# Residuals behind the next step's sums, keys transposed ahead of x, and a shorter router block

## The edit

Within a unit, VectorE makes a unit's two sums before the previous unit's residual, and TensorE transposes ek and m of unit u+2 ahead of x of unit u. GpSimd makes the scales of a group's first norm ahead of the quotient, and VectorE uses them one unit later, behind its scan. The W1 magnitudes are spread over other units, four of them behind the first stage. The second norm's statistics of tiles 13 to 15 come from VectorE (14 and 15 straight from PSUM banks of their own). The choice of two experts counts, for each expert, the logits that beat it; ties are settled by "greater or equal" for earlier experts, in three small comparisons. The exponential is started before that count, the wide copy of the weights is made in two halves, and GpSimd's norms of tiles 10 to 15 wait for it, the values for the lists are made around the first rounds, where the W1 scale was made before; that scale moves to rounds 3 to 7. The diff, cut to its core:

```diff
...
 SCALES1 = {2: 2, 5: 3, 9: 4}
+SHIFTS1 = {0: 1, 3: 2, 6: 3, 10: 4}
 ROWS_IN = {0: (2, 3), 1: (4, 5), 3: (6,), 4: (7,), 5: (8, 9), 6: (10,), 7: (11,), 8: (12,), 9: (13,),
            12: (14,), 13: (15,)}
 SCALES2 = {7: 0, 13: 1, 17: 2}
-NORMS2 = {7: (0,), 8: (1,), 13: (2,), 14: (3,), 15: (4, 5), 17: (6,), 18: (7,), 19: (8, 9)}
-SUMS = range(8, 16)
+NORMS2 = {8: (0,), 9: (1,), 14: (2,), 15: (3,), 16: (4,), 17: (5,), 18: (6,), 19: (7,)}
+SUMS = (10, 11, 14, 15)
+EDGE2 = (0, 2, 6, 10, 13, 16)
...
-        PX, PR, PL = 4, [5, 6], 7
+        PX, PL = 4, 7
+        PR = [5, 6] * (TT // 2 - 1) + [3, 0]
...
+            sp.dma_start(w1_raw[:, :, :], w1_v[:, 0]).then_inc(s_w1, 16)
             sp.wait_ge(s_m, FIRST[5] - RING)
             sp.dma_start(c_sb[:, FIRST[4] - RING:FIRST[5] - RING, :], rows_of(c_v, FIRST[4], FIRST[5])).then_inc(s_c[5], 16)
-            sp.dma_start(w1_raw[:, :, :], w1_v[:, 0]).then_inc(s_w1, 16)
...
-                if t >= 2:
+                if 2 <= t < FIRST[NG - 1]:
                     pe.wait_ge(s_x1, t - 1)
                 for k in range(CT):
-                    last = nc.tensor.transpose(ps[:, PR[t % 2], k * P:(k + 1) * P], x1t[:, g % 2, k, part_t], ident)
+                    last = nc.tensor.transpose(ps[:, PR[t], k * P:(k + 1) * P], x1t[:, g % 2, k, part_t], ident)
...
-                xt(u)
                 if u + 2 < UNITS:
                     kv(u + 2)
+                xt(u)
...
-            top_everywhere(1, 0, PW)
-            pe.wait_ge(b_wide, 1)
             for i in range(TT // Q):
+                if i % (TT // Q // 2) == 0:
+                    pe.wait_ge(b_wide, i // (TT // Q // 2) + 1)
                 last = nc.tensor.transpose(ps[:, 0, i * P:(i + 1) * P], prob_x[:, i, :], ident)
             last.then_inc(b_lanes, 1)
             for r in range(ROUNDS):
                 pe.wait_ge(b_spot, r + 1)
                 nc.tensor.matmul(ps[:, PC, 0:LANES], group16[:, :], spot[:, :], start=True, stop=True).then_inc(b_lane_n, 1)
+                if r == 3:
+                    top_everywhere(1, 0, PW)
...
                 act.wait_ge(s_row, t + 1)
-                nc.scalar.activation(x_sb[:, t, :], ps[:, PR[t % 2], :], ACT.Copy, accum_out=sum2[:, t:t + 1]).then_inc(s_x1, 1)
+                if t >= FIRST[NG - 1]:
+                    act.wait_ge(s_bn2, t - EDGE2[NG - 1] + 1)
+                nc.scalar.activation(x_sb[:, t, :], ps[:, PR[t], :], ACT.Copy, accum_out=sum2[:, t:t + 1]).then_inc(s_x1, 1)
...
-            for t in rows_out(UNITS - 1):
-                take_rows(t)
-                sum_squares(t)
-            for t in tiles_of(NG - 1):
-                take_rows(t)
+            take_rows(TT - 3)
+            take_rows(TT - 2)
             router_copy(1)
-
+            take_rows(TT - 1)
+            w1_half_row(len(SUMS))
             act.wait_ge(b_shift, 1)
-            nc.scalar.activation(pex[:, :, :], lg[:, :, :], ACT.Exp).then_inc(b_exp, 1)
+            nc.scalar.activation(pex[:, :, :], pex[:, :, :], ACT.Exp).then_inc(b_exp, 1)
+            for j in range(len(SUMS) + 1, 2 * CT):
+                w1_half_row(j)
...
-                some = slice(FIRST[g], FIRST[g + 1])
+                some = slice(EDGE2[g], EDGE2[g + 1])
                 if g < NG - 1:
-                    pool.wait_ge(s_sq2, FIRST[g + 1])
+                    pool.wait_ge(s_sq2, EDGE2[g + 1])
                     hold(pool, "pool")
                     nc.gpsimd.tensor_scalar(var2[:, some], sq2[:, some], 1.0 / D, EPS, ALU.mult, ALU.add).then_inc(s_var2, 1)
                 else:
-                    pool.wait_ge(s_mv2, FIRST[g + 1] - FIRST[g])
+                    pool.wait_ge(s_mv2, EDGE2[g + 1] - EDGE2[g])
                     hold(pool, "pool")
-                    nc.gpsimd.tensor_scalar(neg2[:, some], mv2[:, :, 0], -1.0, None, ALU.mult).then_inc(s_neg2, 1)
                     nc.gpsimd.tensor_scalar(var2[:, some], mv2[:, :, 1], EPS, None, ALU.add).then_inc(s_var2, 1)
                 pool.wait_ge(s_var2, g + 1)
                 nc.gpsimd.tensor_tensor(r2_all[:, some], var2[:, some], mhalf[:, some], ALU.pow).then_inc(s_r2, 1)
+                if g == NG - 1:
+                    nc.gpsimd.tensor_scalar(neg2[:, some], mv2[:, :, 0], -1.0, None, ALU.mult).then_inc(s_neg2, 1)
...
-                quotient(u)
                 if u in SCALES1:
                     scales1(SCALES1[u])
+                quotient(u)
...
+            norm2(8)
             scales2(NG - 2)
+            norm2(9)
             scales2(NG - 1)
...
-            for t in range(FIRST[NG - 2], TT):
+            pool.wait_ge(b_wide, 2)
+            for t in range(10, TT):
                 norm2(t)
             for g in range(NG):
...
-                if u == 0:
-                    shifts1(1)
+                if u in SHIFTS1:
+                    shifts1(SHIFTS1[u])
                 for t in STATS.get(u, ()):
                     moments(t)
                 set_starts(u)
                 for t in STATS.get(u, ()):
                     gather_moments(t)
+                sums(u)
                 if u > 0:
                     residual(u - 1)
-                sums(u)
                 if u == 0:
                     dve.wait_ge(setup_p, 1)
                     nc.vector.tensor_copy(wg_mean[:, :], ps[:, PL, 0:E]).then_inc(setup_p, 1)
                     dve.wait_ge(setup_p, 2)
                     nc.vector.tensor_tensor(wg_c[:, :, :], wg_raw[:, :, :], wg_mean[:, :].unsqueeze(1).to_broadcast([P, CT, E]),
                                             ALU.subtract).then_inc(setup_d, 1)
-                if u in SCALES1:
-                    shifts1(SCALES1[u])
             residual(UNITS - 1)
+            for i, t in enumerate(range(EDGE2[NG - 1], TT)):
+                if t < FIRST[NG - 1]:
+                    dve.wait_ge(s_x1, t + 1)
+                    nc.vector.bn_stats(bn2[:, i, :], x_sb[:, t, :]).then_inc(s_bn2, 1)
+                else:
+                    dve.wait_ge(s_row, t + 1)
+                    nc.vector.bn_stats(bn2[:, i, :], ps[:, PR[t], :]).then_inc(s_bn2, 1)
+            for i in range(TT - EDGE2[NG - 1]):
+                dve.wait_ge(s_bn2, i + 1)
+                nc.vector.bn_aggr(mv2[:, i, :], bn2[:, i, :]).then_inc(s_mv2, 1)
...
-            dve.wait_ge(c_w1sum, START + 2 * CT)
-            nc.vector.tensor_reduce(wtop[:, 0:1], wmax[:, 0, :], AX.X, ALU.max).then_inc(c_wtop, 1)
-            for i, t in enumerate(tiles_of(NG - 1)):
-                dve.wait_ge(s_x1, t + 1)
-                nc.vector.bn_stats(bn2[:, i, :], x_sb[:, t, :]).then_inc(s_bn2, 1)
-            for i, t in enumerate(tiles_of(NG - 1)):
-                dve.wait_ge(s_bn2, i + 1)
-                nc.vector.bn_aggr(mv2[:, i, :], bn2[:, i, :]).then_inc(s_mv2, 1)
...
-            dve.wait_ge(s_r2, NG - 1)
             dve.wait_ge(s_ltt, 2)
+            dve.wait_ge(s_r2, 1)
+            step(nc.vector.tensor_tensor(lg[:, 0:SPT, :], routed[:, 0, 0:SPT],
+                                         r2_all[:, 0:SPT].unsqueeze(2).to_broadcast([P, SPT, E]), ALU.mult))
+            dve.wait_ge(s_r2, NG)
             step(nc.vector.tensor_tensor(lg[:, SPT:inner, :].rearrange("p (q b) e -> p q b e", b=CT), routed[:, 1:NG - 1],
                                          r2_all[:, SPT:inner].rearrange("p (q b) -> p q b", b=CT).unsqueeze(3)
                                          .to_broadcast([P, NG - 2, CT, E]), ALU.mult))
-            step(nc.vector.tensor_tensor(lg[:, 0:SPT, :], routed[:, 0, 0:SPT],
-                                         r2_all[:, 0:SPT].unsqueeze(2).to_broadcast([P, SPT, E]), ALU.mult))
-            dve.wait_ge(s_r2, NG)
             step(nc.vector.tensor_tensor(lg[:, inner:TT, :], routed[:, 0, edge:CT],
                                          r2_all[:, inner:TT].unsqueeze(2).to_broadcast([P, SPT, E]), ALU.mult))
             step(nc.vector.tensor_tensor(lg[:, :, :], lg[:, :, :], bg_b[:, :].unsqueeze(1).to_broadcast([P, TT, E]), ALU.add))
+            step(nc.vector.tensor_reduce(lmax[:, :], lg[:, :, :], AX.X, ALU.max))
+            nc.vector.tensor_tensor(pex[:, :, :], lg[:, :, :], over_experts(lmax[:, :]), ALU.subtract).then_inc(b_shift, 1)
 
             mine = lg[:, :, :].unsqueeze(3).to_broadcast([P, TT, E, E])
             theirs = lg[:, :, :].unsqueeze(2).to_broadcast([P, TT, E, E])
             b4 = beats[:, :, :].rearrange("p t (e j) -> p t e j", e=E)
-            t4 = ties[:, :, :].rearrange("p t (e j) -> p t e j", e=E)
             step(nc.vector.tensor_tensor(b4, theirs, mine, ALU.is_gt))
-            step(nc.vector.tensor_tensor(t4, theirs, mine, ALU.is_equal))
-            step(nc.vector.tensor_tensor(ties[:, :, :], ties[:, :, :],
-                                         cst[:, C_TIE:C_TIE + E * E].unsqueeze(1).to_broadcast([P, TT, E * E]), ALU.mult))
-            step(nc.vector.tensor_tensor(beats[:, :, :], beats[:, :, :], ties[:, :, :], ALU.add))
-            step(nc.vector.tensor_reduce(assigned[:, :, :], b4, AX.X, ALU.add))
```

(99 more changed lines are left out.)

## What the kernel has to compute

```python
def _wkv(time_decay, time_first, k, v):          # per batch and channel, over 256 positions
    def step(carry, kv_t):
        aa, bb, pp = carry
        kt, vt = kv_t
        ww = u + kt
        q = jnp.maximum(pp, ww)
        e1 = jnp.exp(pp - q)
        e2 = jnp.exp(ww - q)
        y_t = (e1 * aa + e2 * vt) / (e1 * bb + e2)
        ...
def _L0_ffn_ref(x, Wg, bg, W1, W2):              # 2048 tokens, 4 experts, 512 tokens an expert
    logits = flat_x @ Wg + bg
    top_vals, top_idx = jax.lax.top_k(logits, TOPK)
    ...
    probs = jax.nn.softmax(sparse, axis=-1)
    for i in range(E):
        assigned = (top_idx == i).any(axis=-1)
        score = jnp.where(assigned, probs[:, i], -jnp.inf)
        sel_p, sel_idx = jax.lax.top_k(score, capacity)
        ...
        h = jax.nn.gelu(tok @ W1[i], approximate=False)
        y = h @ W2[i] * p
        out = out.at[sel_idx].add(y)
...
x = x + jnp.tanh(g_xattn[0]) * wkv(layernorm(x), ctx)
x = x + jnp.tanh(g_ffn[0]) * ffn(layernorm(x))
```

## The kernel as it stood

| what | value |
|---|---|
| median of 3 runs | 517.32 us (517.28 to 517.64) |
| profiled execution | 517.26 us |
| its span | 515.5 us |
| TensorE busy | 423.9 us (82%) |
| VectorE busy | 321.2 us (62%) |
| ScalarE busy | 252.1 us (49%) |
| GpSimd busy | 113.2 us (22%) |
| up product, L613, 768 matmuls | 166.4 us, 379 ns each |
| down product, L628, 768 matmuls | 167.4 us, 379 ns each |
| scans, L981, 20 | 37.1 us, 1856 ns each |

### One profiled run, no edit

One profiled execution on the slowest core, in us unless ns is written; L12 is line 12 of the kernel. 1 busy time (PEld: TensorE's weight loads), 2 busy tenths in 40 slices (PEclk: granted clock), 3 DMA queues, 4 the chain that ended last, 5 costly groups with the idle time before them and its releaser, 6 DMA issues.

```text
span 515.5 us, 7235 instructions
## 1 busy us (share of the span) xinstructions
PE 423.9 (82%) x2012; PEld 203.5 (39%) x2012; DVE 321.2 (62%) x609; ACT 252.1 (49%) x377; POOL 113.2 (22%) x118
## 2 busy tenths in 40 slices
PE   0665758771017999999999999999999999999992
PEld 0442434340003444444444444444444544444440
DVE  4977979967874999328278825547951826772000
ACT  3624659992461555776155479235567715550000
POOL 1735543755003100312100040210022110000211
PEclk9998779886557999999999999999999999999997
DMA  7827311148902250663800092750038111000221
GB/s 226 333 81 279 130 41 44 40 179 306 330 0 83 81 245 0 222 208 79 293 15 1 5 370 52 236 151 0 1 131 297 20 22 20 0 0 2 27 36 20
DMA packets 24691, 59.31 MB, mean 115 GB/s; under 512 B 3040, under 2 KB 3040, under 8 KB 22624
## 3 DMA queue, kind: packets, MB, share of 16 engines
q1 hardware_dynamic: 19072, 50.69, 26.6%
q0 software_dynamic: 3584, 8.39, 8.1%
q10 hardware_dynamic: 2016, 0.02, 0.2%
HBM read 46.51 MB, written 12.58 MB: 115 GB/s over the span
## 4 chain that ended last, share of the span: by engine, by line
PE 67%; DVE 6%; issue 1%; ACT 1%; POOL 1%; DMA 1%; ACTq 0%; POOLq 0%; DVEq 0%
PE ps L613 32%; PE ps L628 32%; DVE arena L1195 1%; PE ps L576 1%; DMA arena<-xn_table,idx 1%; POOL arena L910 0%; DVE arena L1252 0%; PE ps L539 0%; DVE reached L1207 0%; ACT rows L686 0%; DVE spot L1204 0%; DVE digit L1210 0%; ACT square L693 0%; POOL result L919 0%; DVE cand L1216 0%
## 5 line engine op out<-in xcount | busy, mean ns | idle before, releaser
L613 PE MATMUL ps<-arena,early 128*128 128x512 f16 x768 | 166.4, 379 | 1.3 <-ACT arena L777 1.3
L628 PE MATMUL ps<-arena 128*128 128x512 f16 x768 | 167.4, 379 | 0.0
L613 PEld LDWEIGHTS ps<-arena,early 128*128 x768 | 75.0, 98 | 91.9 <-issue 2.1
L628 PEld LDWEIGHTS ps<-arena 128*128 128x128 f16 x768 | 74.9, 98 | 88.6
L792 ACT ACTIVATE arena<-ps,up 128x512 f32<-128x512 f32 x64 | 44.0, 687 | 84.0 <-PE ps L613 81.3
L1323 DVE TENSOR_SCALAR arena<-ps,yscale 128x512 f32<-128x512 f32 x16 | 12.0, 750 | 82.7 <-PE ps L628 61.3
L919 POOL DMA_INDIRECT result<-arena,idx x16 | 26.0, 1624 | 160.1 <-DVE arena L1323 158.5
L787 ACT ACTIVATE arena<-rows,down x64 | 45.6, 713 | 30.1 <-PE ps L628 30.1
L1308 DVE SCALAR_TENSOR_TENSOR arena<-arena,h_down 128x512 f32 x64 | 48.1, 752 | 9.7 <-DVE arena L1306 0.8
L1283 DVE SCALAR_TENSOR_TENSOR early<-w_raw,down,early 128x2048 f16<-128x2048 f32 x16 | 36.9, 2347 | 26.3 <-ACT early L753 22.3
L910 POOL DMA_INDIRECT arena<-xn_table,idx x16 | 17.1, 1071 | 160.8 <-DVE plist L1266 157.1
(11 more groups left out here) (162 smaller groups left out, 388.2 us busy)
## 6 DMA issues: line engine op xcount, KB each, us to landing
w_raw<-in_L_ffn_W SPq DMA_DIRECT2D x4, 4096.0 KB
rows<-in_L_ffn_W SPq DMA_DIRECT2D x4, 4096.0 KB, 16.4
rows<-in_x SPq DMA_DIRECT2D x3, 1024.0 KB, 9.9
result<-rows SPq DMA_DIRECT2D x3, 1024.0 KB, 5.7
early<-in_ctx SPq DMA_DIRECT2D x4, 512.0 KB, 7.3
early<-in_ctx SPq DMA_DIRECT2D x2, 1024.0 KB, 6.5
xn_table<-arena SPq DMA_DIRECT2D x4, 512.0 KB, 3.3
xn_table<-arena SPq DMA_DIRECT2D x2, 1024.0 KB, 4.3
```

The lines of the kernel that those rows point to most:

```text
L613: last = nc.tensor.matmul(ps[:, PH[q], :], w[:, k, at], t[:, k, :], start=n == 0, stop=n == 3 * CT - 1)
L628: last = nc.tensor.matmul(ps[:, PY[s % 2], :], h[:, t, s * P:(s + 1) * P], w[:, t, :], start=t == 0 and n == 0, stop=t == HT - 1 and n == 2)
```

## Forecast, written ahead of the run

The prediction took VectorE to bound the kernel up to 113 us. Its terms, 7.7 + 1.2 + 1.1 + 3.2 - 2.8, gave 10.4 us gained and a forecast of 506.9 us, range 503.3 to 510.3.

## On the chip

Run time went down by 2.7%.

The kernel after takes 503.64 us (median; 503.26 to 503.99), against 517.48 us for the kernel before, both medians of four runs. The ratio is 0.9726, 95% interval 0.9706 to 0.9746: 13.8 us faster. That is 3.3 us better than the likeliest time of the prediction, and inside the stated range, 0.3 us from its lower edge.

The account below looks back on a forecast made before the run.

Parts of the forecast that it names:

- First stage bound by VectorE, three waits, worth 7.7 us: Middle groups of first stage: second and third wait for GpSimd's power go, about 1.3 us of the first stays; 7.7 us gained.
- Last units, 1.2 us, held there by ScalarE: Last units: later residuals hide five waits (1.8 us), but ScalarE needs 2.7 us a unit, so 1.2 us counted.
- From the last residual to the bias add, 1.1 us: After last residual: moments of tiles 14 and 15 without ScalarE's copies, one square gone; bias add 1.1 us sooner.
- Router block, 3.2 us: Router block: three 256-element passes and a threshold go, three small comparisons come in, wide product halved; 3.2 us gained.
- Search rounds even, 0: Search rounds: six GpSimd norms meet the first rounds, faster late rounds stand against copies ahead of them; taken to cancel.
- The late W1 scale, a loss of 2.8 us: Before the first expert: scale 8.2 us later delays weight rounding, W2 magnitudes and TensorE's work behind them; 2.8 us lost.
- The strongest rival, TensorE at its lower clock through forty products and 15 us lost: Warming products and first expert's: TensorE stays slow, some 0.38 us each, 15 us, ending at 522 us; chance of slower 0.02.

## Review

### Why the prediction was right, and where its sizes missed

The main cause of the 13.8 us is that VectorE no longer stands still in the first stage for GpSimd's scales of the next group. Before the change it waited three times, 9.5 us in all (2.76, 3.46 and 3.27), for a power that GpSimd had queued behind a quotient. With only that part put into the kernel before (power ahead of the quotient, shifts one unit later), the kernel took 507.3 us against 517.5: 10.2 of the 13.8 us. With only the other part of that stage (sums ahead of the residual, keys transposed ahead of x) it took 514.8 us, and the three waits were still 2.37, 2.80 and 2.61 us. With both it took 505.9. The forecast named this cause and its sign rightly; its 506.9 us was 3.3 us too slow, and the measured time lies close to the lower edge of its range.

Point by point:

- *First stage bound by VectorE, three waits, worth 7.7 us.* The mechanism was right and the size too small: the trace gives 10.4 us from the scan of the first unit to that of the twelfth, behind all three (16.41 to 76.77 us before, 16.52 to 66.48 after). This is the term that was mis-sized. The prediction let 1.3 us of the first wait stay, and charged a shift that meets a GpSimd product about 1.0 us more. In fact only 0.6 us of the first wait stayed (from the scan of the third unit to that of the fifth it was 9.94 us before and 7.78 after, 2.16 of 2.76 us gone). And the charge was no new cost: the shifts before already held it (1.22 us for the first operation in each of the two later waits, against 0.16 in the first wait). They became cheaper instead: the two operations of the second wait took 2.44 us (46.48 to 48.92) and those of the third 1.42 us before, and 1.82 and 0.83 us after, since the first of each pair now met only the tail of a product (0.58 us where it had been 1.22). Nor do the stated parts give 7.7 us: 9.49 less 1.3 is 8.2, and less 1.0 for one shift 7.2.
- *Last units, 1.2 us, held there by ScalarE.* From the scan of the twelfth unit to the last residual the traces give 1.45 us (36.28 before, 34.83 after). That a lighter load of ScalarE is needed for it was not borne out: with both parts of the first stage in the kernel before and the W1 magnitudes left where they were, the last residual came at 101.5 us, and with them spread, in the kernel after, at 101.3.
- *From the last residual to the bias add, 1.1 us.* Measured 0.98. No run had this part alone; in the run with both parts of the first stage and nothing else the stretch was 6.45 us, as before (6.46).
- *Router block, 3.2 us.* Measured 3.50, but made up otherwise than priced. The three passes left out were priced at 0.89 us each, what they took beside GpSimd's norms; one such pass takes 0.42 us alone, as the comparison that is left shows. In the kernel after with the norms let in again, the block lost 1.16 us. So 2.3 us come from the shorter block and the rest from GpSimd standing still beside it. (The priced pieces of this term add to 2.7 us; the other 0.5 is the hidden exponential, for which VectorE had been idle 0.32 us.) The Trainium skill, in "SBUF — State Buffer", section "SBUF: two separate sides", says that VectorE and GpSimd share a pair of ports as "an exclusive lock, not a bandwidth split", which a VectorE operation with two SBUF inputs takes part in against a GpSimd operation that reads SBUF. The trace agrees here: the bias add over 64 elements, with both inputs in SBUF, took 0.23 us alone and 0.54 and 0.62 us beside norms, while a reduction of the same 64 elements took 0.22 both times. One row is not explained so: the comparison of 256 elements, with both inputs in SBUF, took 0.43 us beside the norms.
- *Search rounds even, 0.* Measured 0.06 us slower. The norms that left the block met the first two rounds (0.46 us: the rounds took 20.41 us with the norms let into the block, 20.87 with them held), and the rest of the rounds gave about as much back.
- *The late W1 scale, a loss of 2.8 us.* Measured 2.5, and shown to be the cause: with the scale made again in the first five rounds, the stretch from the end of the search to the first up product went back from 21.5 to 18.9 us and the kernel took 501.6 us. The chain named was the right one (scale, rounding, magnitudes, second scale, warming products, transposes); it ended 2.4 us behind the list of tokens.
- *The strongest rival, TensorE at its lower clock through forty products and 15 us lost.* The warming products did run longer at 1.2 GHz (5.33 us for twelve, 4.50 before), but then TensorE was at 2.4 GHz: the granted clock was 0.99 from 149.0 to 151.5 us and 1.00 behind. On the path it cost next to nothing: from the start of the warming products to the first up product it was 10.31 us, 10.19 before, when the transposes of the tokens still waited for the tokens themselves.

All but one term came within 0.3 us of what the traces show; the sum was short by 3.4 us in 13.8, of which the first term is 2.7.

### What to carry to other kernels

When an in-order engine waits for a tiny result, look at what stands ahead of that result in the producer's queue: here a power of 0.7 to 1.0 us behind a quotient of 0.7 to 1.3 us, itself at the end of a chain through two engines, cost the bound engine 3 us each time, and swapping two lines (with the consumer one unit later) gave most of the gain. Price a pass that is left out by what it takes alone, and its share of contention apart. And follow what a shorter stage pulls up behind it: the W1 scale, moved back by four search rounds, cost nothing in the rounds and 2.5 us fifteen microseconds later. The load of W2 stood close behind as the next limit. Its issue stands in SyncE's queue behind the stores of GpSimd's norms, which the change holds back, and so it came 7.6 us into the rounds (0.3 us before). Once the scale was early, ScalarE waited 4.17 us for this load; but VectorE waited only 0.30 us for what ScalarE made of it, so at most that is to be had there. The early scale together with norms that are not held was not tried.

### What the runs showed of the hardware

- A VectorE operation on four elements, of one SBUF input and two constants, took 1.20 us beside a GpSimd product of two tensors (0.17 us alone), and ended with the product (44.88 and 44.85 us). Its time in the trace thus holds the wait: no idle time is shown ahead of it. The same operation on two elements took 0.21 us beside a norm.
- A comparison of 256 elements took 0.92 us beside GpSimd's norms in the kernel before, and 0.43 us beside them in the kernel after with the norms let in again. Why the second got through so quickly was not tried.
- GpSimd's power over a few columns takes about 0.7 us for two, 0.85 to 0.88 for three and 1.0 for four. A scale for so few tiles is thus no small thing on the chain that waits for it.
